# A companion for group 0: a second set of tiles for group 1, and the two expert banks lent to groups 0 and 1

**Profile.** One profiled execution on the slowest core, in us unless ns is written; L12 is line 12 of the kernel. 1 busy time (PEld: TensorE's weight loads), 2 busy tenths in 40 slices (PEclk: granted clock), 3 DMA queues, 4 the chain that ended last, 5 costly groups with the idle time before them and its releaser, 6 DMA issues.

```text
span 754.5 us, 19091 instructions
## 1 busy us (share of the span) xinstructions
PE 704.5 (93%) x8046; PEld 506.3 (67%) x8046; DVE 536.6 (71%) x1150; ACT 412.2 (55%) x680; POOL 215.9 (29%) x543
## 2 busy tenths in 40 slices
PE   6989899997999999999999999999999998999983
PEld 6958587476567675866677667766767766666652
DVE  3608458797778877887998987898788776564532
ACT  2244426754655677657675665566656564645331
POOL 4212032234402341604063405061414044022312
PEclk8979999998999999999999999999999999999997
DMA  7100100500000001000001000000000000000000
GB/s 156 35 16 2 29 2 0 150 2 2 29 9 3 2 1 30 24 16 1 2 9 30 1 9 2 16 9 3 2 16 2 1 2 15 1 3 1 15 15 14
DMA packets 23971, 12.65 MB, mean 17 GB/s; under 512 B 6408, under 2 KB 23376, under 8 KB 23888
## 3 DMA queue, kind: packets, MB, share of 16 engines
q1 hardware_dynamic: 21840, 10.51, 5.4%
q10 hardware_dynamic: 2048, 0.94, 0.5%
HBM read 9.35 MB, written 2.10 MB: 15 GB/s over the span
## 4 chain that ended last, share of the span: by engine, by line
PE 78%; DVE 9%; ACT 6%; POOL 4%; issue 2%; DMA 1%; POOLq 0%; DVEq 0%
PE A L877 18%; PE B L877 17%; PE Y L877 16%; PE H L877 15%; PE B L1123 3%; PE H L886 3%; PE A L881 2%; PE B L881 2%; ACT A L395 2%; ACT hid L395 1%; ACT xn L400 1%; DMA cin<-in_ctx_dram 1%; PE A L1019 1%; POOL hs L316 1%; POOL hs L306 1%
## 5 line engine op out<-in xcount | busy, mean ns | idle before, releaser
L877 PE MATMUL H<-xmT,w_s 128*128 128x512 f32 x256 | 137.4, 618 | 7.8 <-ACT hid L395 7.8
L395 ACT ACTIVATE hid<-H,b_s 128x512 f32<-128x512 f32 x128 | 87.7, 685 | 95.0 <-PE H L877 94.5
L877 PEld LDWEIGHTS Y<-w_s,hid 128*128 128x128 f32 x1024 | 121.3, 192 | 19.9 <-issue 17.2
L306 POOL TENSOR_TENSOR hs<-stats 128x4 f32<-128x4 f32 x48 | 16.9, 353 | 411.0 <-DVE stats L605 410.9
L877 PE MATMUL Y<-w_s,hid 128*128 128x128 f32 x1024 | 126.4, 277 | 2.2 <-DVE acc L854 1.4
L854 DVE SCALAR_TENSOR_TENSOR acc<-Y,wgt,acc 128x128 f32<-128x128 f32 x256 | 71.8, 343 | 49.0 <-PE Y L877 48.4
L886 PE MATMUL H<-ident 128*128 128x128 f32 x510 | 64.9, 280 | 1.7 <-POOL ident L294 1.7
L886 PEld LDWEIGHTS H<-ident 128*128 128x128 f32 x510 | 58.9, 144 | 4.9 <-issue 2.2
L877 PEld LDWEIGHTS H<-xmT,w_s 128*128 128x128 f32 x256 | 39.0, 189 | 31.6 <-ACT hid L395 18.6
L795 DVE TENSOR_REDUCE mx<-B 128x16 f32<-128x1024 f32 x32 | 39.1, 1223 | 18.7 <-PE B L877 18.4
L316 POOL TENSOR_TENSOR hs<-hs,mhalf 128x4 f32<-128x4 f32 x48 | 50.7, 1055 | 3.8
(11 more groups left out here) (194 smaller groups left out, 1323.0 us busy)
## 6 DMA issues: line engine op xcount, KB each, us to landing
xin<-in_x_dram SPq DMA_DIRECT2D x8, 256.0 KB, 3.3
out_dram<-xb SPq DMA_DIRECT2D x8, 256.0 KB, 2.3
cin<-in_ctx_dram SPq DMA_DIRECT2D x7, 256.0 KB, 3.3
min_<-in_mask_BxSxS_ik_dram SPq DMA_DIRECT2D x8, 128.0 KB, 2.7
w_s<-in_L_ffn_W_dram SPq DMA_DIRECT2D x1, 1024.0 KB
cin<-in_ctx_dram ACTq DMA_DIRECT2D x1, 256.0 KB, 4.3
hh<-in_L_ffn_w_down_dram ACTq DMA_DIRECT2D x1, 176.0 KB, 4.7
hh<-in_L_ffn_w_gate_dram ACTq DMA_DIRECT2D x2, 64.0 KB, 6.0
```

The costliest lines, as they stand in the source:

```text
L306: pl.tensor_tensor(w[:, 0], st[:, :, 1], st[:, :, 4], ALU.subtract)
L395: return act.activation(dst, source, f, **kw)
L877: return pe.matmul(o, l, r, start=start, stop=stop)
```

**Old kernel.**

- Median of 3 runs: 758.95 us (755.32 to 759.46)
- The profiled execution's own time: 757.0 us
- Its span, first to last instruction: 754.5 us
- TensorE busy: 704.5 us, 93% of the span
- VectorE busy: 536.6 us, 71%
- ScalarE busy: 412.2 us, 55%
- GpSimd busy: 215.9 us, 29%
- TensorE's clock, mean of the span: 0.976 of full

**Task.**

```python
x = x + tanh(g_xattn[0]) * L0_xattn(layernorm(x), ctx, ctx)       # 16 heads of 8; q, k to unit length; (q.k)^2, no softmax
x = x + tanh(g_ffn[0])   * L0_ffn(layernorm(x))                   # blocks of 16 rounded to FP4, silu(gate)*up, rounded, down
x = x + tanh(g_xattn[1]) * L1_xattn(layernorm(x), ctx, ctx, mask) # one head of 128, masked softmax
x = x + tanh(g_ffn[1])   * L1_ffn(layernorm(x))                   # encoder layer: 16 heads, then top 2 of 8 experts, two norms
```

**Change tried.**

1. Group 1 (`OTHER`) gets tiles of its own for the `a_` stages: it writes `B2` and `B1` where the other groups write `A2` and `A1`. Its SBUF tiles are ones whose proper use comes later: `xmT` for the queries and keys, `P4` for the squares, `qT4`, `hT4`, `oT4`, `pT1`, and the experts' `hid` and `acc`, which now lie in one tile `pool` (GpSimd clears it at the start). So group 1's first attention no longer waits for group 0's tiles.
2. `H` and `Y` become one tile `HY` of two banks. Until the first expert it takes the odd tiles of `a_s0` of group 0, the odd tiles of `f_gu` of groups 0 and 1, and all four `s_t` of group 0 (`ASIDE`). Two score tiles, or two FFN tiles, can then be in flight at once.
3. The fillers `w` write `HY` too, so they wait until the last such tile before them has been read; `e_hid.0:0` and `e_bias:0` wait for the last of all.
4. `ORDER` is written anew for all engines. The stages are the same ones; 397 fillers in 30 places stand where 510 stood in 40. On TensorE 124 stages that are not fillers stand ahead of `e_hid.0:0` where 125 stood (`a_ctx:4` now follows it). After it the order differs by neighbours that change places, through all groups.
5. On SyncE `l_e` comes first in the string and `l_1` after the second mask. On VectorE `c_mask:0` comes ahead of `f_w.0:0`.

```diff
-        hid = sb("hid", [2, FCH, N]); acc = sb("acc", [2, T, P])
+        pool = sb("pool", [2 * FCH * N + 2 * N])
...
-        A2 = bank("A2", 2); A1 = bank("A1"); B2 = bank("B2", 2); B1 = bank("B1"); H = bank("H"); Y = bank("Y")
+        A2 = bank("A2", 2); A1 = bank("A1"); B2 = bank("B2", 2); B1 = bank("B1"); HY = bank("HY", 2)
+        H, Y = HY[:, 0:512], HY[:, 512:1024]
+        OTHER = (1,)
...
+        set1 = dict(A2=B2, A1=B1, qk=xmT[:].rearrange("p a (t d) -> p a t d", t=T), A0=P4, kT0=qT4, hT0=hT4,
...
+        ASIDE = {("a_s0", 0): (1, 3), ("f_gu", 0): (1, 3), ("f_gu", 1): (1, 3), ("s_t", 0): (0, 1, 2, 3)}
+        def bank_of(stage, g, k=0):
+            if k in ASIDE.get((stage, g), ()):
+                return "HY"
+            b = BANK[stage]
+            return {"A2": "B2", "A1": "B1"}[b] if stage[0] == "a" and g in OTHER else b
...
         def claim(pe, stage, g, k=0):
-            after(pe, free[BANK[stage]], FREED[stage, k, g] - READERS.get(stage, 1))
+            if bank_of(stage, g, k) == "HY":
+                aside[0] = FREED[stage, k, g]
+            after(pe, free[bank_of(stage, g, k)], FREED[stage, k, g] - READERS.get(stage, 1))
...
                 def w(g, n):
+                    after(pe, free["HY"], aside[0])
                     for _ in range(n):
                         pe.transpose(H[:, 0:P], ident[:], ident[:])
...
     "SyncE": """
-        c_m:0 a_c:0 l_1:0 a_c:1 c_m:1 a_x:0 a_c:2 a_x:1 c_m:2 a_x:2 a_c:3 l_e:0 a_c:4 a_x:3 c_m:3 c_m:4 a_x:4 a_c:5
+        l_e:0 a_c:0 c_m:0 a_c:1 c_m:1 l_1:0 a_x:0 a_x:1 a_c:2 a_c:3 a_x:2 a_x:3 a_c:4 c_m:2 c_m:3 a_x:4 a_x:5 a_c:5
```

More of the change, by code:

```diff
@@ L1122, in s_t @@
                         a = head_at(2 * pr)
[L1123 to L1124 removed]
+                        last = pe.transpose(PAIR[bank_of("s_t", g, t)][:, P * pr:P * pr + P], P4[:, t % 2, a:a + P], ident[:])
+                    last.then_inc(full[bank_of("s_t", g, t)], 1)
                 def s_av(g, t):
@@ new lines @@
+        w.20:0 a_w:0 a_ctx:0 w.16:0 a_wo:0 a_kv:0 a_ctx:1 w.30:0 a_n1t:0 w.10:0 a_q:0 w.32:0 f_wd:0 a_kv:1 w.18:0
+        a_kt:0 a_qt:0 w.22:0 a_s0.0:0 a_sh.0:0 a_s0.1:0 a_sh.1:0 a_n1t:1 a_s0.2:0 a_av.0:0 a_sh.2:0 a_s0.3:0
+        a_av.1:0 a_sh.3:0 a_av.2:0 a_av.3:0 a_q:1 a_o0:0 w.6:0 f_w:0 c_kv:0 w.45:0 a_n1t:2 w.17:0 f_qxt:0 w.5:0
+        f_gu.0:0 f_gu.1:0 a_qt:1 f_gu.2:0 f_gu.3:0 a_kt:1 w.6:0 a_s0.0:1 a_sh.0:1 w.8:0 a_s0.1:1 a_sh.1:1 w.8:0
+        a_s0.2:1 a_av.0:1 a_sh.2:1 w.8:0 a_s0.3:1 a_av.1:1 a_sh.3:1 a_av.2:1 a_av.3:1 f_qht:0 f_qhu:0 a_o0:1 f_dn:0
@@ new lines @@
+        a_ctx:2 w.5:0 a_kv:2 a_q:2 w.28:0 c_n3t:0 w.5:0 c_q1:0 w.6:0 c_s:0 w.6:0 f_qxt:1 w.18:0 f_gu.0:1 c_pt:0
+        f_gu.1:1 a_n1t:3 c_av:0 a_qt:2 f_gu.2:1 c_kv:1 f_gu.3:1 a_kt:2 a_ctx:3 a_s0.0:2 a_sh.0:2 s_n4t:0 w.7:0
+        s_k4:0 s_v4:0 a_s0.1:2 a_av.0:2 a_sh.1:2 s_q4:0 a_s0.2:2 s_s.0:0 a_sh.2:2 s_sh.0:0 a_av.1:2 a_av.2:2
+        a_s0.3:2 a_sh.3:2 s_s.1:0 s_sh.1:0 a_av.3:2 s_t.0:0 a_o0:2 s_s.2:0 s_sh.2:0 a_q:3 s_av.0:0 s_t.1:0 a_kv:3
+        w.16:0 f_qht:1 s_s.3:0 s_sh.3:0 f_qhu:1 s_av.1:0 s_t.2:0 f_dn:1 w.10:0 s_av.2:0 s_t.3:0 w.11:0 s_av.3:0
@@ new lines @@
+        a_n1t:4 w.7:0 f_qxt:2 w.5:0 f_gu.0:2 c_n3t:1 s_o4:0 c_q1:1 a_qt:3 c_s:1 w.4:0 f_gu.1:2 w.13:0 f_gu.2:2
+        c_pt:1 w.5:0 c_av:1 f_gu.3:2 s_n5t:0 c_kv:2 a_kt:3 e_hid.0:0 a_ctx:4 s_gate:0 e_hid.1:0 a_s0.0:3 s_n4t:1
+        a_sh.0:3 s_v4:1 s_k4:1 a_s0.1:3 e_hid.2:0 a_sh.1:3 a_av.0:3 s_gt:0 s_q4:1 a_s0.2:3 a_av.1:3 s_s.0:1 a_sh.2:3
+        s_sh.0:1 e_bias:0 a_s0.3:3 a_av.2:3 a_sh.3:3 s_s.1:1 e_hid.3:0 s_sh.1:1 a_av.3:3 e_out.0:0 a_o0:3 s_t.0:1
+        e_out.1:0 e_hid.4:0 s_s.2:1 s_sh.2:1 f_qht:2 s_av.0:1 f_qhu:2 e_hid.5:0 a_kv:4 a_q:4 s_t.1:1 e_out.2:0
@@ new lines @@
+        e_hid.2:1 a_av.2:4 a_av.3:4 f_qht:3 e_bias:1 s_s.1:2 f_qhu:3 s_sh.1:2 e_hid.3:1 a_o0:4 s_t.0:2 f_dn:3
+        s_s.2:2 s_sh.2:2 a_kv:5 s_av.0:2 e_out.0:1 s_t.1:2 a_q:5 e_hid.4:1 s_av.1:2 s_t.2:2 e_hid.5:1 e_out.1:1
+        e_hid.6:1 s_s.3:2 c_n3t:3 s_sh.3:2 e_out.2:1 c_q1:3 e_hid.7:1 c_s:3 s_av.2:2 f_qxt:4 e_hid.8:1 f_gu.0:4
+        s_t.3:2 e_hid.9:1 a_n1t:6 s_av.3:2 e_out.3:1 e_hid.10:1 s_o4:2 f_gu.1:4 c_pt:3 e_hid.11:1 c_av:3 f_gu.2:4
+        c_kv:4 a_ctx:6 f_gu.3:4 e_out.4:1 e_hid.12:1 a_qt:5 s_n5t:2 a_kt:5 e_hid.13:1 s_n4t:3 s_gate:2 e_out.5:1
@@ new lines @@
+        e_hid.8:2 c_s:4 f_gu.2:5 e_hid.9:2 e_out.3:2 e_hid.10:2 c_pt:4 f_gu.3:5 c_av:4 a_qt:6 s_n5t:3 e_out.4:2
+        a_kt:6 e_hid.11:2 a_s0.0:6 s_gate:3 a_sh.0:6 e_hid.12:2 c_kv:5 a_ctx:7 e_hid.13:2 a_s0.1:6 e_out.5:2 s_n4t:4
+        a_sh.1:6 e_hid.14:2 s_gt:3 s_k4:4 a_av.0:6 e_out.6:2 a_s0.2:6 s_v4:4 a_sh.2:6 a_av.1:6 e_hid.15:2 s_q4:4
+        a_av.2:6 a_s0.3:6 s_s.0:4 a_sh.3:6 s_sh.0:4 e_out.7:2 a_av.3:6 f_qht:5 s_s.1:4 f_qhu:5 s_sh.1:4 e_hid.0:3
+        a_o0:6 s_t.0:4 f_dn:5 e_bias:3 a_kv:7 s_s.2:4 e_hid.1:3 s_sh.2:4 s_av.0:4 a_q:7 e_hid.2:3 s_t.1:4 e_out.0:3
```

410 lines of the change are left out of this document (203 added, 207 removed).

**Estimate beforehand.** After 201.4 us TensorE's own work sets the pace; before that, group 0's chain up to `e_hid.0:0`. The terms sum to 8.3 us gained: 748.7 from the profiled execution, 750.6 from the median, said as 750; range 743 to 758.

**Outcome.** Faster: a run takes 1.1% less time than it did.

Over 20 runs each the changed kernel takes 751.0 us at the median (744.24 to 756.05), the kernel before 757.73 (755.13 to 760.18): the ratio is 0.9892, with a 95% interval of 0.9865 to 0.9919. The forecast was 750. The profiled execution is one of the longer ones, 753.57 us with a span of 751.3.

What follows compares the result with a forecast made beforehand.

Steps and rivals of the forecast that it cites:

- start: Kernel's start: the mask makes the FFN weights' rounding 5.3 us late, partly regained; net loss 1.5 us, bounds 0 to 4.
- scores of group 0: Group 0's scores and output product: 12.5 us at full clock instead of 17.0; gain 1.5 to 4.5, taken as 3.0.
- norm and rounding: ScalarE's part of `f_qx:0` no longer waits behind group 2's norm; gain at most 1.65 us, taken as 1.1.
- FFN tiles: Group 0's four FFN tiles, 11.8 us before: two pairs of banks gain 4.5 us, 3.5 with the clock at half.
- group 1's scores: Fillers wait for `HY` until VectorE's last FFN pass; 13.4 us from there to the last values, loss 1.7 us.
- down product: Transposes to the end of `f_dn:0`: 6.5 us instead of 9.1; gain 2.6 us, 1.6 at the low clock.
- rest up to `e_hid.0:0`: Later chain: 0.8 us lost at `a_ctx:2`, 0.5 gained by `s_t` in `HY`, 0.6 by `a_ctx:4` behind the first expert product.
- The mask lands at 20.2: Transfers at the start: the remaining 3.16 MB take 10.2 us at 310 GB/s, so `f_w.0:0` starts at 20.7.
- The rule on rings: Transfers at the start: DMA engines go round between rings, so SyncE's 2 MB delay the mask but not ScalarE's weights.
- The banks were not the limit: Rival on group 0's scores and FFN tiles: both gain nothing, time 757 to 758 us; chance 0.07.
- the clock eats it: Rival: fewer fillers let the clock fall at group 1's scores and down product, costing 5 us: 755; chance 0.14.
- There its work sets the pace, not the banks: Encoder, 138 to 180 us: VectorE, busy 39.9 of 42 us, sets the pace; `s_t` in `HY` gains only 0.5 us.

Runs made afterwards that it cites:

- e4: Changed kernel with the odd FFN tiles of group 0 put back in `A2`; 751.8 us, ratio 0.9894.
- e8: Changed kernel without the four runs of fillers (6, 8, 8, 8) around group 1's scores; 749.7 us, ratio 0.9885.
- e1: Changed kernel with the first mask issued first and the experts' 2 MB after context tile `a_c:3`; 743.9 us, ratio 0.9816.
- e3: Changed kernel with both the edit of e1 and the edit of e2; 738.7 us, ratio 0.9737.
- e9: As e3, with three more runs of fillers (7, 10, 11) in group 0's encoder writing `A1`; 738.1 us, ratio 0.9717.
- e5: Changed kernel with VectorE taking the first mask behind `a_k:0`, the experts' 2 MB still first; 750.4 us, ratio 0.9885.
- e10: As e5, with group 1's context tile issued ahead of the experts' 2 MB; 746.7 us, ratio 0.9835.
- e6: Changed kernel with the odd score tiles of group 0 put back in `A2`; 764.6 us, ratio 1.0063.
- e7: Changed kernel with group 0's encoder transposes (`s_t`) put back in `B2`; 756.9 us, ratio 0.9966.
- e2: Changed kernel with the four runs of fillers around group 1's scores writing `A1`, not waiting for `HY`; 745.1 us, ratio 0.9817.
- e11_same: Changed kernel unchanged, a second profiled execution; 753.40 us.
- e12_same: Changed kernel unchanged, a third profiled execution; 745.58 us.

**Why the prediction came out, point by point.**

The number was right, the sum under it was not. That the median fell on it is luck: the sum of 8.3 us describes neither kind of execution, which gain 3.2 and 11.2, and 751.0 is a time between them. The forecast also started from a median of three runs, 758.95; over twenty it is 757.73, and by the same sum 749.4 would have been foretold. Gains (+) and losses against before, in us, in the profiled execution and in the short one:

| term | foretold | 753.57 us | 745.58 us |
|---|---|---|---|
| start | -1.5 | -5.1 | -4.7 |
| scores of group 0 | +3.0 | +5.9 | +5.9 |
| norm and rounding | +1.1 | +0.5 | +0.5 |
| FFN tiles | +4.5 | +5.5 | +5.5 |
| group 1's scores | -1.7 | -8.4 | -1.2 |
| down product | +2.6 | +2.4 | +2.8 |
| rest up to `e_hid.0:0` | +0.3 | +2.4 | +2.4 |
| sum | 8.3 | 3.2 | 11.2 |

- **What bounds the kernel.** Right. From the first expert product to the end every profiled execution takes 552.9 to 554.9 us, before the change 553.0 (only `e4` and `e8` 556.1 and 556.2), and what a version gains it gains ahead of it. `e_hid.0:0` was foretold at 193 (190 to 198): 198.29 (just outside), 196.09 and 190.24.
- **Start.** The mechanism was right (`e1`), the size was not. "The mask lands at 20.2" is the step that failed. I reckoned that the transfers follow each other at 310 GB/s; instead SyncE was held at its issues, from 18 to 23 us the transfers ran at 171 GB/s, and VectorE could start the mask at 23.12. From this come 2.8 of the 3.6 us missed. The rest is what the order gives back: of a rounding 5.3 us late 3.8 were to come back, of 8.1 us there came 3.0.
- **The rule on rings.** ScalarE's last weight landed 10.3 us after its issue, 8.1 and 7.4 in the other two profiled executions, 4.7 before the change and 5.9, 4.6 and 4.3 with the 2 MB late (`e1`, `e3`, `e9`): it was held up. I had read the Trainium skill's page "DMA: Bandwidth & Descriptors" (Queues, rings and completion order) as saying that another ring's 2 MB don't hold it up. The page gives the order in which rings are served; that a transfer on one ring lands no later beside a large one on another does not follow from it, the landings here show the contrary, and no term of mine stood for that. In the changed kernel it ends no wait, since the mask came later still (that weight landed at 21.9, the mask was used at 23.1); in `e5` and `e10` it is what VectorE waits for.
- **Scores of group 0.** "I take the middle, 3.0" was too careful: the clock held, and the stage took 11.2 us, 1.3 less than my own count at full clock, since `a_q:1` lies beside the copy of the values. `e6` shows that the banks are the cause: without them 22.0 us, at half clock. How much of the 10.8 is the wait and how much the clock is not separated.
- **FFN tiles.** Right in mechanism, 1.0 too small. `e4` takes the banks away and has 11.4 us.
- **The banks were not the limit.** This rival had 0.07, and `e4`, `e6` and `e7` refute it: 5.1, 10.8 and up to 3.7 us. The page "TensorE: Matmul & The Clock Gate" (HAM oscillation) of the Trainium skill reports no further gain from double-buffering PSUM in its kernel; the runs here show the contrary where the bank's reader is another engine that takes nearly as long as the product (1.02 us of squares for 1.40 of scores).
- **Group 1's scores.** This term has the sum's largest error. I had seen that the fillers wait for `HY`, and the step that failed is that "I count 13.4 us" took the full clock for everything behind them. That is the short execution (12.8). In two of three profiled executions the clock falls there, as the rival "the clock eats it" had it, at the very place it named; its price was 5 us, and the executions differ by 7.2 in this term. By their mean clock the thirteen longer runs are of this kind, which only a profile of each could show. I gave it 0.14. `e2` has fillers that don't wait: 1.00 from 80 to 100 us, and next to no spread in four runs. Its gain is that the long kind is gone: its median, 745.1, is that of the changed kernel's shortest seven.
- **Encoder.** "There its work sets the pace, not the banks" failed. VectorE was to stay over 90% busy; it is 35.41 of 42 us, 84%. A busy VectorE did not mean that nothing was to be gained there, since TensorE waits for it (2.11 and 1.68 us in `e7`): `e7` puts up to 3.7 us on the banks, and without them the new order loses 1.2 against before.
- **Fillers.** That fewer of them are no saving in themselves holds, and `e8` goes further: with 30 left out the first expert product comes 4.5 us earlier than in the long execution, since a wait is gone, but 3.6 later than in the short one, at half clock.
- **Other marks.** `f_w.0:0` was to start at 20 to 22, `f_dn:0` to end near 98 to 100; it is 23.5, and 106.3 or 98.3. TensorE's clock ahead of the experts, said to stay above 0.90, is 0.91.
- **Range and tail.** 743 to 758 held both kinds of runs. The neighbours that change places after 201 us cost nothing measurable: 490.2 us of TensorE against 489.0.

Settled are the place and the price of most of the spread (5.9 of the 7.8 us between `e11_same` and `e12_same`; the rest is lost behind the first expert product), and that the fillers' wait for `HY` belongs to its cause. Open is why the clock falls in some executions and holds in others, with the same 2.15 us of waiting ahead.
